# Score products of two heads at a time, and the second normalisation on GpSimd

## What was changed

The keys are written twice, into `kb[P, UB, 2, T]`: slot 0 holds the even heads' rows and zeros elsewhere, slot 1 the odd heads' rows. One product of 64 rows (two heads) by 512 columns (256 keys for each of the two slots) then gives the scores of both heads. `in_pair` holds the ones and zeros, one column for each slot. The first half of a score step writes the masks of both banks and the product of both high parts; the second half has the two products with a low part. The bank pair of step s alternates with the unit's parity, and q and k of the next unit go to the banks that step 2 used. The heads stand in their natural order. The normalisation of the second layer norm goes from four ScalarE instructions to two instructions of GpSimd, in front of gain and shift. The buffer `hid` is placed over `kb`.

```diff
+            kb = [sb(f"kb_{n}", [P, UB, 2, T], F32R, blocks_ctx) for n in ("hi", "lo")]
+            def bank_of(par, s):
+                return 2 * ((s + par) % 2)
+            def q_bank(par):
+                return ps[:, bank_of(1 - par, 2), :]
+            def k_bank(par):
+                return ps[:, bank_of(1 - par, 2) + 1, :]
...
                     def make_x2(unit):
+                        pool.wait_ge(zb_made[1].sem, zb_made[1].done(unit - 1))
+                        pool.wait_ge(ln_rstd[1].sem, ln_rstd[1].done(unit))
+                        over = [t[:, 1, :].unsqueeze(2).broadcast_to([P, UT, D]) for t in (rs1, nm1)]
+                        nc.gpsimd.tensor_tensor(z2[:], y2[:], over[0], ALU.mult).then_inc(z2_scaled.sem, 1)
+                        pool.wait_ge(z2_scaled.sem, z2_scaled.done(unit))
+                        nc.gpsimd.tensor_tensor(z2[:], z2[:], over[1], ALU.add).then_inc(z_made[1].sem, 1)
                         pool.wait_ge(x2T_mm.sem, x2T_mm.done(unit - 1))
                         scale(1, unit, z2, G2, BE2, x2)
...
                         act.wait_ge(k_mm.sem, k_mm.done(unit))
-                        nc.scalar.activation(k_[0][:], ps[:, 1, :], ACT.Copy).then_inc(k_hi.sem, 1)
+                        for slot in range(2):
+                            nc.scalar.activation(kb[0][:, :, slot, :], k_bank(par).rearrange("p (b c) -> p b c", b=UB),
+                                                 ACT.Copy, scale=in_pair[:, slot:slot + 1]).then_inc(k_hi.sem, 1)
...
                             qkv(unit + 1, 1 - par)
-                        if back:
-                            normalise(1, unit - 1, y2, z2)
                         turn_p(unit, 3)
...
                         dve.wait_ge(k_hi.sem, k_hi.done(unit))
-                        nc.vector.tensor_tensor(k_[1][:], ps[:, 1, :], k_[0][:].bitcast(F32),
-                                                ALU.subtract).then_inc(k_lo.sem, 1)
+                        for slot in range(2):
+                            last = nc.vector.scalar_tensor_tensor(
+                                kb[1][:, :, slot, :], k_bank(par).rearrange("p (b c) -> p b c", b=UB),
+                                in_pair[:, slot:slot + 1], kb[0][:, :, slot, :].bitcast(F32), ALU.mult, ALU.subtract)
+                        last.then_inc(k_lo.sem, 1)
...
-                    def score(unit, s, half):
-                        if s == 0 and half == 0:
-                            pe.wait_ge(q_lo.sem, q_lo.done(unit))
-                            pe.wait_ge(k_lo.sem, k_lo.done(unit))
-                        if half == 0:
-                            pe.wait_ge(exp_made.sem, exp_made.done(unit, s - 1))
-                        else:
-                            pe.wait_ge(s_half.sem, s_half.done(unit, s + 1))
-                        b, qt = divmod(s, 2)
-                        for bank in range(2):
-                            nc.tensor.matmul(scores(s)[:, 2 * bank + half, :], identb[:], maskb[:, qt, :],
-                                             start=True, stop=False)
-                        for n, (a, c) in enumerate(((0, 0), (0, 1), (1, 0))):
-                            for bank in range(2):
-                                j = 2 * bank + half
-                                rows_h = slice(head(j) * HD, (head(j) + 1) * HD)
-                                last = nc.tensor.matmul(scores(s)[:, j, :], q[a][rows_h, s * P:(s + 1) * P],
-                                                        k_[c][rows_h, b * T:(b + 1) * T], start=False, stop=n == 2)
+                    def score(unit, par, s, half):
+                        b, qt = divmod(s, 2)
+                        if half == 0:
+                            if s == 0:
+                                pe.wait_ge(q_hi.sem, q_hi.done(unit))
+                                pe.wait_ge(k_hi.sem, k_hi.done(unit))
+                            pe.wait_ge(exp_made.sem, exp_made.done(unit, s - 1 if s > 1 else 0))
+                            for bank in range(2):
+                                nc.tensor.matmul(ps[:, bank_of(par, s) + bank, :], identb[:],
+                                                 maskb[:, qt, :].unsqueeze(1).broadcast_to([P, 2, T]),
+                                                 start=True, stop=False)
+                        elif s == 0:
+                            pe.wait_ge(q_lo.sem, q_lo.done(unit))
+                            pe.wait_ge(k_lo.sem, k_lo.done(unit))
+                        for n, (a, c) in enumerate(((0, 0), (0, 1), (1, 0))):
+                            if (n > 0) == half:
+                                for bank in range(2):
+                                    pair = slice(bank * PAIR, (bank + 1) * PAIR)
+                                    last = nc.tensor.matmul(ps[:, bank_of(par, s) + bank, :],
+                                                            q[a][pair, s * P:(s + 1) * P],
+                                                            kb[c][pair, b, :, :].rearrange("p a b -> p (a b)"),
+                                                            start=False, stop=n == 2)
```

More of the change, by code:

```diff
@@ L31 @@
 I, F, G, O = range(4)
+PAIR = 2 * HD
 Y_SLOTS = 6
@@ L958, in build @@
             q = [sb(f"q_{n}", [P, UW], F32R, ctx) for n in ("hi", "lo")]
-            k_ = [sb(f"k_{n}", [P, UW], F32R, ctx) for n in ("hi", "lo")]
+            blocks_ctx = ctx.enter_context(ExitStack())
+            kb = [sb(f"kb_{n}", [P, UB, 2, T], F32R, blocks_ctx) for n in ("hi", "lo")]
+            blocks_ctx.close()
+            hid = sb("hid", [P, 2, 2, UW], F32, ctx)
+            in_pair = sb("in_pair", [P, 2], F32, ctx)
             V3 = sb("V3", [P, 2, 3, UT, HEADS, HD + 1], BF16, ctx)
@@ L981, in build @@
             z_made = [count("z1_made"), count("z2_made")]
+            z2_scaled = count("z2_scaled")
             zg_made = [count("zg1_made"), count("zg2_made")]
@@ L992, in build @@
             q_lo = count("q_lo")
-            k_hi = count("k_hi")
+            k_hi = count("k_hi", 2)
             k_lo = count("k_lo")
+            pair_made = sem("pair_made")
             v_1 = count("v_1")
@@ L998, in build @@
             v_3 = count("v_3")
-            s_half = count("s_half", UT)
             s_mm = count("s_mm", UT)
@@ L1017, in build @@
             PS_T, PS_O, PS_G = 4, 6, 7
-            hid = sb("hid", [P, 2, 2, UW], F32, ctx)
             y3 = sb("y3", [P, Y_SLOTS, UT, D], F32, ctx)
@@ L1039, in build, with scores @@
             PAIRS = UNITS // 2
[L1041 to L1046, removed]
+            def bank_of(par, s):
+                return 2 * ((s + par) % 2)
+            def scores(par, s):
+                at = bank_of(par, s)
+                return ps[:, at:at + 2, :].rearrange("p a (b c) -> p (a b) c", b=2)
+            def q_bank(par):
+                return ps[:, bank_of(1 - par, 2), :]
+            def k_bank(par):
+                return ps[:, bank_of(1 - par, 2) + 1, :]
             with nc.Block() as block:
@@ L1061, in _ @@
                 def _(pool):
-                    for c in (*ln_rstd, *zg_made, *zb_made, x1b_made, v_2, v_3, late_sums, rs3_made, zg3_made):
+                    for c in (*ln_rstd, z2_scaled, z_made[1], *zg_made, *zb_made, x1b_made, v_2, v_3, late_sums, rs3_made, zg3_made):
                         c.start(pool)
@@ L1169, in _ @@
                 def _(act):
-                    for c in (u1_made, xp_out, *z_made, x1T_out, q_hi, k_hi, v_1, exp_made, pT_hi, oT_out, x2T_out,
+                    for c in (u1_made, xp_out, z_made[0], x1T_out, q_hi, k_hi, v_1, exp_made, pT_hi, oT_out, x2T_out,
                               gelu_made, z3_made):
@@ L1200, in turn_x2, with normalise @@
                         take(unit, x2T_mm, X2T[:, bass.ds(unit * UW, UW)], x2T_out)
[L1202 to L1205, removed]
+                    def normalise(unit):
+                        act.wait_ge(ln_rstd[0].sem, ln_rstd[0].done(unit))
+                        act.wait_ge(x1_made.sem, x1_made.done(unit - 1))
                         for k in range(UT):
-                            last = nc.scalar.activation(z[:, k, :], src[:, k, :], ACT.Identity,
-                                                        bias=nm1[:, n, k:k + 1], scale=rs1[:, n, k:k + 1])
-                        last.then_inc(z_made[n].sem, 1)
+                            last = nc.scalar.activation(z1[:, k, :], t1[:, k, :], ACT.Identity,
+                                                        bias=nm1[:, 0, k:k + 1], scale=rs1[:, 0, k:k + 1])
+                        last.then_inc(z_made[0].sem, 1)
                     def qkv(unit, par):
                         act.wait_ge(q_mm.sem, q_mm.done(unit))
-                        nc.scalar.activation(q[0][:], ps[:, 0, :], ACT.Copy, scale=SCALE).then_inc(q_hi.sem, 1)
+                        nc.scalar.activation(q[0][:], q_bank(par), ACT.Copy, scale=SCALE).then_inc(q_hi.sem, 1)
                         act.wait_ge(k_mm.sem, k_mm.done(unit))
```

(99 more changed lines are left out.)

1 line of the change is left out of this document (removed).

## The program it belongs to

```python
B, N, D = x.shape                      # 32, 256, 128; H = 4 heads, hd = 32
xp = jnp.einsum('mn,bnf->bmf', L_norm, x)
h = _layernorm(xp @ Wc + bc, g1, be1)
x1 = jax.nn.relu(h) + x
q = (x1 @ Wq).reshape(B, N, H, hd).transpose(0, 2, 1, 3)   # k, v alike
scores = jnp.einsum('bhnd,bhmd->bhnm', q, k) / np.sqrt(hd)
scores = jnp.where(adjacency[None, None] > 0, scores, -1000000000.0)
o = jnp.einsum('bhnm,bhmd->bhnd', jax.nn.softmax(scores, axis=-1), v)
o = o.transpose(0, 2, 1, 3).reshape(B, N, D) @ Wo + bo
x2 = _layernorm(x1 + o, g2, be2)
m = jax.nn.gelu(x2 @ W1 + b1, approximate=False) @ W2 + b2
return _layernorm(x2 + m, g3, be3)
```

## Where the time went without the edit

| | |
|---|---|
| median of three executions | 904.17 us |
| the profiled execution, its span | 901.64 us, 899.8 us |
| busy, share of the span: PE, PEld, DVE | 90%, 73%, 73% |
| busy, share of the span: ACT, POOL | 67%, 41% |
| stretch 550 to 600 us, busy of 50 us: PE, DVE, ACT, POOL | 49.39, 39.53, 39.16, 29.45 us |
| granted TensorE clock, 450 to 800 us | 1.00 |

### One profiled run, no edit

The page is one execution under the profiler, slowest core; times in us unless marked ns, Lnnn a source line. Parts: engine busy times, 40 slices in busy tenths (PEclk is TensorE's granted clock), DMA queues, the critical chain, the costliest instruction groups (busy, mean ns, idle before and its releaser), DMA issues.

```text
span 899.8 us, 19572 instructions
## 1 busy us (share of the span) xinstructions
PE 810.6 (90%) x7059; PEld 655.8 (73%) x7059; DVE 656.6 (73%) x1527; ACT 601.8 (67%) x1236; POOL 369.2 (41%) x417
## 2 busy tenths in 40 slices
PE   5999969899999989984499999999999999997993
PEld 4999956677788867763267777788777877775662
DVE  6799849977777776658167777777777777774565
ACT  1677759867566455644277777777787777775675
POOL 5378500000002230007234555566666655553666
PEclk9999989999999999997699999999999999998997
DMA  8000000000000000010000000000000000000012
GB/s 313 2 1 1 1 1 1 0 1 1 1 0 1 1 1 0 1 49 5 0 2 2 3 2 1 0 0 0 0 0 0 0 0 0 1 2 1 25 71 94
DMA packets 5816, 13.13 MB, mean 15 GB/s; under 512 B 896, under 2 KB 2048, under 8 KB 5504
## 3 DMA queue, kind: packets, MB, share of 16 engines
q1 hardware_dynamic: 5760, 12.41, 3.7%
HBM read 8.21 MB, written 4.19 MB: 14 GB/s over the span
## 4 chain that ended last, share of the span: by engine, by line
PE 16%; POOL 13%; ACT 9%; issue 8%; DVE 5%; POOLq 1%; ACTq 0%; DVEq 0%
PE ps L1573 2%; PE ps L1491 2%; PE ps L1512 2%; ACT prob L1226 2%; POOL z L1087 2%; POOL rs L1078 2%; PE ps L1650 2%; PE ps L1546 2%; POOL X L1114 2%; POOL V L1101 2%; POOL x L1089 2%; ACT probT L1235 2%; ACT z L1207 2%; POOL V L1103 1%; PE ps L1640 1%
## 5 line engine op out<-in xcount | busy, mean ns | idle before, releaser
L688 PE MATMUL ps<-Hhi,WX 128*128 128x512 f32 (+2 forms) x460 | 153.1, 398 | 10.3 <-ACT go_l L732 5.7
L1226 ACT ACTIVATE prob<-ps,negmax 128x256 f32<-128x256 f32 x256 | 100.6, 488 | 24.1 <-DVE negmax L1356 24.1
L688 PEld LDWEIGHTS ps<-Hhi,WX 128*128 128x128 f32 x460 | 87.4, 190 | 35.3 <-ACT go_l L732 12.2
L732 ACT ACTIVATE l_room<-ps,bias 128x512 f32<-128x512 f32 (+2 forms) x98 | 65.9, 673 | 64.7 <-PE ps L688 62.6
L1364 DVE TENSOR_TENSOR probT<-ps,probT 128x512 f16<-128x512 f32 x128 | 82.4, 686 | 35.3 <-ACT probT L1235 35.3
L797 POOL TENSOR_TENSOR Hsum<-Hhi,Hlo 128x512 f32<-128x512 f32 x12 | 18.6, 1574 | 200.8 <-DVE Hlo L785 200.8
L1356 DVE TENSOR_REDUCE negmax<-ps 128x4 f32<-128x1024 f32 x64 | 78.2, 1221 | 23.3 <-PE ps L1546 22.5
L688 PE MATMUL ps<-Hlo,WX 128*128 128x512 f32 (+2 forms) x230 | 90.6, 394 | 0.0
L688 PE MATMUL ps<-hhi_l,WH 128*128 128x512 f32 (+2 forms) x256 | 75.3, 396 | 7.1 <-DVE hhi_l L783 7.1
L1573 PEld LDWEIGHTS ps<-V,probT 128*128 128x128 f16 x2560 | 70.9, 96 | 14.0 <-issue 9.0
L1573 PE MATMUL ps<-V,probT 128*128 128x33 bf16 x2560 | 76.1, 178 | 5.3 <-DVE probT L1364 4.3
(11 more groups left out here) (198 smaller groups left out, 2137.0 us busy)
## 6 DMA issues: line engine op xcount, KB each, us to landing
X<-in_x SPq DMA_DIRECT2D x8, 512.0 KB, 7.8
out<-res SPq DMA_DIRECT2D x16, 256.0 KB, 2.0
W_raw<-in_Wih SPq DMA_DIRECT2D x1, 1024.0 KB, 11.9
W_raw<-in_Whh SPq DMA_DIRECT2D x1, 1024.0 KB, 13.2
l_room<-in_rows SPq DMA_DIRECT2D x1, 576.0 KB, 3.4
adjT<-in_adjT SPq DMA_DIRECT2D x1, 256.0 KB, 2.7
adj_sb<-in_adj SPq DMA_DIRECT2D x1, 256.0 KB, 4.0
l_room<-in_W SPq DMA_DIRECT2D x2, 128.0 KB, 3.5
```

The lines of the kernel that those rows point to most:

```text
L688: return nc.tensor.matmul(ps[:, 4 * L + g, 0:N], W[:, w, p - 1, g * P:(g + 1) * P], v, start=start, stop=stop)
L732: a = nc.scalar.activation(buf[dst[g]][:, L, 0:N], ps[:, 4 * L + g, 0:N], ACT.Tanh if g == G else ACT.Sigmoid, bias=bias[:, 4 * (p - 1) + ...
L1226: last = nc.scalar.activation(prob[:, s % 2, h, :], scores(s)[:, h, :], ACT.Exp, bias=negmax[:, s % 2, h:h + 1])
```

## A guess before measuring

TensorE was taken to bound the kernel before; then GpSimd's ring, 20.8 + 2.65 + 0.6 = 24.1 us, 24.3 with the second k_hi. Fifteen units at 1.1 us more are 17 us: 921 us, range 904 to 932.

## Measured

Slower: a run takes 4.4% more time than it did.

The kernel after took 943.49 us (median; 942.79 to 943.55), against 903.37 us for the kernel before (median of four executions each): a ratio of 1.044, interval 1.0419 to 1.0461. It is slower, as forecast, but by 40 us where 17 were forecast, and outside the range.

The account below looks back on a forecast made before the run.

Parts of the forecast that it names:

- TensorE bounds the kernel before: Between 450 and 800 us: TensorE sets the 23.2 us per unit, busy 49.17 of 50 us.
- The change takes work from TensorE: Score products: half as many, each twice as wide, two row halves side by side; no size given for the saving.
- GpSimd's ring takes over at 24.3 us a unit: Dependences through GpSimd and VectorE between units: 20.8 us of work grows to 24.3 us, and TensorE's saving turns idle.
- The 0.51 us of idle time of VectorE before q_lo: VectorE between z plus shift and the end of vrest: 0.51 of 7.54 us idle, taken off as slack.
- the second copies of the keys: Second k_lo adds 0.6 us; second k_hi, ahead of V on ScalarE, may add 0.2 to 0.4 us.
- the two new instructions: Normalisation behind the split of V on GpSimd: about 1.27 us each, 2.65 us with a semaphore step.
- the 1.80 us of idle time between the last late sum and ve: GpSimd waiting for the moments of t1, 619.40 to 621.21: 1.80 us counted within 2.3 us of slack.
- The strongest opposite case: GpSimd's two broadcast-scalar instructions cost half, the chain closes at 22.4 us, TensorE's saving shows: 892 us; chance of faster 0.15.

Follow-up runs that it names:

- the long fills: Kernel after with the late sums made one unit later and two write-only GpSimd fills of 1120 bf16 columns in their old place; 928.82 us.

## Afterwards

### Why the prediction had the direction right and the size wrong

**The main cause.** The two normalisation instructions on GpSimd push the two late sums behind them onto VectorE's moments of t1. With nothing changed but the place of the two late sums, one unit later into idle time of GpSimd, a unit took 23.80 us in place of 26.11 and the kernel 915.3 us in place of 943.5: 28 of the 40 us. The place costs in two ways, and each was shown by itself. GpSimd's queue ahead of ve, the first step of its next norm, gets longer. And VectorE's small sums of two SBUF operands end only when the GpSimd instruction that they met ends: 1.25 us for one that takes 0.16. The low part of probT comes 1.7 us late, TensorE stands 1.70 us, and in nine units of the loop its granted clock then falls from 1.00 to 0.50 (2.4 to 1.2 GHz) for some 3 us.

**"TensorE bounds the kernel before."** Its rows show it: 49.17 of 50 us busy.

**"The change takes work from TensorE."** Hardly. Half as many products of twice the columns are the same columns. Two halves of a score step took 0.86 to 0.87 us each before; the new first half takes 0.96 us (627.06 to 628.02 in the run with the late sums moved) and the second 0.66 (628.61 to 629.27). That is 0.11 us a step, 0.45 us a unit, 7 us in all at best, and it never reached the time: with the normalisation on ScalarE and one copy of the keys, a kernel that leaves out the odd heads' scores took 904.1 us against 902.7, TensorE as busy as before. Where the 0.45 us went isn't shown.

**"GpSimd's ring takes over at 24.3 us a unit."** The prediction followed a closed chain of dependences through GpSimd and VectorE from one unit to the next. The chain is there: with VectorE kept free of stalls and 2.0 us of pure writes in the late sums' place, GpSimd's queue alone set the start of ve, a unit took 24.45 us and the kernel 922.8 us. That this is close to the forecast is luck: the writes are shorter than the two late sums (2.5 us), and these stand elsewhere in that kernel. For the kernel after the sum was some 0.7 us too low. There GpSimd waits 0.57 us in front of ve in each unit, and units at full clock take 25.54 us, so without the stall a unit would take about 25.0 us, an estimate from these two figures. Two terms were too small. The 0.51 us of idle time of VectorE before q_lo, a wait for ScalarE's q_hi, was taken off as slack, and it didn't close: it was 0.51 us in the run with the pure writes too. And the second copies of the keys cost 1.27 us where 0.8 to 1.0 were taken. One term was too large: the two new instructions took 1.04 us each, not 1.27, and put the next one back by 2.30 us, not 2.65.

**The step that failed: the 1.80 us of idle time between the last late sum and ve counted as slack.** It was slack for GpSimd, but not for VectorE. What VectorE does in just those microseconds, reading two operands from SBUF for the moments, was in the same timeline and was put at nothing. The stall was shown by itself: two GpSimd instructions of 0.68 us in that place that read SBUF gave 922.7 us, two of 0.57 us that only write gave 914.8 us. The clock was missed too: in the loop of the kernel before (460 to 800 us) TensorE's longest wait for another engine is 1.0 us, once, and the clock is 1.00. Of the 23 us between forecast and result, about 10 are the ring's sum that came out 0.7 us a unit too low, and the rest is the stall and the clock.

**"The second copies of the keys add 0.6 us, and 0.2 to 0.4."** Right in kind, too small, and the path was another. From the end of the last exponential to the end of vrest there were 2.41 us before and 3.68 after, 1.27 us more. That uses up the slack ahead of the xp products, which wait for vrest's bank, 0.54 us in each unit. With the normalisation on ScalarE, so without any of the GpSimd part, the two copies gave 914.4 us and one copy 904.1 us, the latter measured against a kernel before of 902.7 us and the former against 906.4: 8 us against 1.4, so about 7 us for the second copies.

**The account.** Of 40 us, 8 stay with the normalisation on ScalarE (914.4 against 906.4), nearly all of it the second key copies; 29 more come with the GpSimd part (943.5 against 914.4), and 3 lie within the drift of the kernel before between the sets of runs. The 29 us are 30.9 us of the loop, from the first q_hi to the last (387.5 against 356.6), and lie in its last thirteen units. They split roughly so: GpSimd's longer queue, from 23.8 to 25.0 us a unit, 16 us; the stall on top of it, 0.57 us a unit, 7 us; the clock, 0.91 us in each of nine units, 8 us. This split is an estimate and depends on the order in which the causes are taken; no run isolates the clock. Nor do the two parts of the change simply add. The GpSimd part on the kernel before cost 21.5 us (927.9 against 906.4) and the keys alone 8, and both together 8 to 11 us more than that sum. With the GpSimd part alone VectorE stood 1.1 us a unit in the mean, with both 1.7 us.

**The strongest opposite case** was that the two GpSimd instructions would take half as long, with the ring at 22.4 us. By the prediction's own terms half of 2.65 us off 24.1 to 24.3 leaves 22.8 to 23.0 us, so the 892 us didn't follow. They were shorter by a fifth, and nothing came of it.

### What to carry to other kernels

Idle time in front of a wait is slack only if the other engines' instructions in that time don't collide with what will fill it. Before work is moved to GpSimd, look at what VectorE does in the time that the whole queue is pushed into, not only at the instructions that move. A VectorE instruction of 4 columns that takes 1.25 us where its twin takes 0.16 is the sign, and it counts as busy, so no list of VectorE's own waits shows it. In a sum around a closed chain, idle time that waits for another engine counts as slack only if that engine isn't fed by the same chain: 0.51 us taken off in front of q_lo stayed 0.51 us when the chain closed. And a product that gets wider by as much as it gets rarer saves TensorE next to nothing; its preparation on the other engines is then a pure cost.

### What the runs showed of the hardware that was not expected

- A VectorE sum of two SBUF operands ends 0.02 to 0.03 us behind the GpSimd instruction that it met (613.97 and 614.00; 615.22 and 615.25), though it has only 4 columns and takes 0.16 us elsewhere.
- Which VectorE operation waits depends on what GpSimd does. Against two sums that read SBUF, the sums of two operands waited (0.36 and 0.65 us). Against fills that only write, these took 0.16 us, and the scaling of one SBUF operand took 1.30 us; written with two operands it took 0.16 us.
- GpSimd's 512 columns with a scalar spread over each row of 128 took 1.04 us; with a row of constants, 1.27 us.
- A TensorE wait of 1.70 us was followed by a clock of 0.50 for some 3 us in one unit, and in the next an equal wait (1.71 us) was not. With the GpSimd part alone a wait of 1.13 us was followed by a clock of 0.50 for some 7 us, and such units took 26.8 us where others took 24.3. With the long fills a wait of 1.00 us stood in the loop, and the clock was 1.00 from 500 to 800 us. So the length of the wait alone doesn't decide it in these runs.
